# A local-attention stage with other work on GpSimd, TensorE, ScalarE and VectorE, and another order of issue

**Profiler page.** One profiled execution on the slowest core, in us unless ns is written; L12 is line 12 of the kernel. 1 busy time (PEld: TensorE's weight loads), 2 busy tenths in 40 slices (PEclk: granted clock), 3 DMA queues, 4 the chain that ended last, 5 costly groups with the idle time before them and its releaser, 6 DMA issues. The chain is left out here.

```text
span 508.9 us, 12380 instructions; the slowest of 8 cores (501.8 to 508.9 us)
## 1 busy us (share of the span) xinstructions
PE 422.7 (83%) x4480; PEld 292.7 (58%) x4480; DVE 319.9 (63%) x845; ACT 328.4 (65%) x981; POOL 154.2 (30%) x175
## 2 busy tenths in 40 slices
PE   8796589898988898889879897996799788866973
PEld 3365356666675676567656665675446554743651
DVE  2762688578858785888488758852263537454642
ACT  2543268978896988789878878895234245644430
POOL 1010157544644473447254734640000000000000
PEclk9798789999999999999999999999599999988895
DMA  5897000411041103121211100010000000000000
GB/s 148 279 285 229 1 1 22 147 43 48 23 146 43 59 23 136 43 60 43 115 44 58 32 2 2 12 33 1 1 1 1 3 0 1 3 1 1 3 1 10
DMA packets 9227, 26.75 MB, mean 53 GB/s; under 512 B 1872, under 2 KB 5712, under 8 KB 8272
## 3 DMA queue, kind: packets, MB, share of 16 engines
q1 hardware_dynamic: 8592, 25.02, 15.7%
q10 hardware_dynamic: 576, 0.96, 0.7%
HBM read 22.69 MB, written 0.13 MB: 45 GB/s over the span
## 5 line engine op out<-in xcount | busy, mean ns | idle before, releaser
L1475 POOL TENSOR_TENSOR scratch<-scratch,l_rs 128x512 f32<-128x512 f32 x48 | 52.8, 1099 | 94.4 <-DVE l_rs L1528 94.4
L1463 POOL TENSOR_TENSOR scratch<-scratch 128x512 f32<-128x512 f32 x48 | 60.8, 1267 | 36.4 <-DVE scratch L1493 36.4
L1409 ACT ACTIVATE scratch<-banks,l_mn 128x128 f32<-128x128 f32 x192 | 67.6, 366 | 2.2 <-DVE l_mn L1522 1.5
L1248 PE MATMUL banks<-l_wa,l_y 128*128 128x512 f32 x96 | 54.8, 654 | 4.8 <-ACT scratch L1380 2.7
L760 DVE TENSOR_REDUCE x_mrow<-banks 128x2 f32<-128x512 f32 x64 | 40.5, 684 | 9.2 <-PE banks L631 8.6
L741 ACT ACTIVATE scratch<-banks 128x512 f32<-128x512 f32 x48 | 24.8, 603 | 31.7 <-PE banks L649 18.0
L1490 DVE TENSOR_TENSOR scratch<-banks,l_tab 128x512 f32<-128x512 f32 x48 | 33.1, 690 | 13.6 <-PE banks L1248 12.7
L1470 POOL TENSOR_TENSOR scratch<-scratch,l_rn 128x256 f32<-128x256 f32 x48 | 30.8, 641 | 34.7 <-DVE l_rn L1512 34.7
L1409 ACT ACTIVATION_READ_ACCUMULATOR scratch<-banks,l_mn 128x1 f32 x192 | 39.5, 206 | 0.0
L1265 PE MATMUL banks<-cf,scratch 128*128 128x128 f32 x192 | 29.7, 277 | 11.3 <-issue 11.3
L752 POOL TENSOR_SCALAR x<-x,gbo 128x256 f32<-128x256 f32 x2 | 1.8, 924 | 117.6 <-DVE gbo L795 117.6
(11 more groups left out here) (212 smaller groups left out, 928.9 us busy)
## 6 DMA issues: line engine op xcount, KB each, us to landing
l_wa<-in_wa SPq DMA_DIRECT2D x6, 1536.0 KB, 7.1
l_wf<-in_wf SPq DMA_DIRECT2D x6, 580.5 KB, 3.6
l_wa<-in_wa SPq DMA_DIRECT2D x6, 512.0 KB, 3.5
w<-in_w SPq DMA_DIRECT2D x1, 2752.0 KB, 13.7
l_vm<-scratch SPq DMA_DIRECT2D x24, 96.0 KB, 2.0
l_qkscale<-in_qkscale SPq DMA_DIRECT2D x1, 768.0 KB, 17.3
l_vm<-scratch SPq DMA_DIRECT2D x24, 32.0 KB, 1.9
cf<-in_cf ACTq DMA_DIRECT2D x1, 448.0 KB, 10.2
```

Of the source, the lines that this page charges most:

```text
L1248: pe.matmul(qk_bank, t.y[:, tile * P:(tile + 1) * P], weights(d)[:, n * BANK:(n + 1) * BANK], start=True, stop=True).then_inc(projected, 1)
L1409: ins = act.activation(t.pr[:, N % 2, x, :], r_bank[hh][:, c * P:(c + 1) * P], ACT.Exp, scale=-1.0, bias=t.mn[:, N % 2, x:x + 1], accum_ou ...
L1463: pool.tensor_tensor(qk, ta, tb, ALU.add).then_inc(rotated, 1)
L1475: pool.tensor_tensor(p, p, t.rs[:, N % 2, :].unsqueeze(2).broadcast_to([P, 4, P]), ALU.mult).then_inc(p_normed, 1)
```

**Starting point.**

| | before |
|---|---|
| median of three executions | 510.32 us (508.11 to 511.96) |
| the profiled execution | 511.58 us, span of its slowest core 508.9 us |
| PE, PEld | 422.7 us (83%), 292.7 us (58%) |
| DVE | 319.9 us (63%) |
| ACT | 328.4 us (65%) |
| POOL | 154.2 us (30%) |

**Reference program.**

```python
for i in range(DEPTH):                       # DEPTH = 6, HEADS = 16, DIM_HEAD = 64, WINDOW = 32
    x = attn_layer(shift_tokens(x), Wqkv[i], q_scale[i], k_scale[i], Wo[i]) + x
    x = ffn_layer(shift_tokens(x), ln_g[i], ln_b[i], W1[i], b1[i], W2[i], b2[i]) + x
def attn_layer(x, Wqkv, qs, ksc, Wo):
    q, k, v = split_heads(x @ Wqkv)
    q, k = l2norm(q) * qs, l2norm(k) * ksc
    q = q * cos * scale + rotate_half(q) * sin * scale
    k = k * cos / scale + rotate_half(k) * sin / scale
    sim = where(mask, -max, 8.0 * q @ k.T)   # own window and the one before
    return join_heads(softmax(sim) @ v) @ Wo
...
x = x + tanh(g_ffn[3]) * quantised_ffn(layernorm(x))   # last block: layernorm, scale by the largest, one product
```

**Patch.** In every step of the local transformer, the refinement of the inverse norms moves from DVE (three instructions) to POOL (four), and queries and keys are scaled by one instruction on POOL instead of one on DVE and one on POOL. The row minima are taken negated, and two new products on PE add them to the scores in PSUM (identity times the minima, broadcast along the row, in float32r). Then one exp covers all four score blocks, in place of four with bias and accumulated sum, and DVE sums the rows from SBUF. TIMETABLE is replaced by another one, with LAYER_TIME 923 in place of 974. In the last block, idle products (128x512 bf16, into an unused bank) stand between the real ones.

```diff
+            def add_minima(N, given):                    # PE
+                if N == 0:
+                    pe.wait_ge(ident_ready, 1)
+                pe.wait_ge(mins_ready, N + 1)
+                for hh in range(2):
+                    mm = pe.matmul(r_bank[hh].rearrange("p (c k) -> p c k", c=2), t.ident_r[:, :],
+                                   t.mn[:, N % 2, 2 * hh:2 * hh + 2].unsqueeze(2).broadcast_to([P, 2, P]),
+                                   start=False, stop=True, skip_group_check=True)
+                mm.then_inc(mins_added, 1)
...
             def exps(N, given):                          # ACT
-                act.wait_ge(mins_ready, N + 1)
+                act.wait_ge(mins_added, N + 1)
                 after(act, p_turned, N - 1)
-                after(act, recip_ready, N - 1)
-                for x in range(4):
-                    hh, c = divmod(x, 2)
-                    ins = act.activation(t.pr[:, N % 2, x, :], r_bank[hh][:, c * P:(c + 1) * P], ACT.Exp, scale=-1.0,
-                                         bias=t.mn[:, N % 2, x:x + 1], accum_out=t.ps[:, N % 2, x:x + 1])
-                ins.then_inc(exps_done, 1)
+                after(act, probs_summed, N - 1)
+                act.activation(t.pr[:, N % 2, :, :].rearrange("p (h c) k -> p h (c k)", h=2), g.ps[:, 2:4, 0:SEQ],
+                               ACT.Exp, scale=-1.0).then_inc(exps_done, 1)
...
-            def normalise_keys(N, given):                # POOL
+            def refine(N, given):                        # POOL
+                r, n2, w = t.rn[:, N % 2, :], t.n2[:, N % 2, :], t.nw[:, N % 2, :]
+                pool.wait_ge(guess, N + 1)
+                pool.tensor_tensor(w, r, r, ALU.mult).then_inc(refined, 1)
+                pool.wait_ge(refined, 3 * N + 1)
+                pool.tensor_tensor(w, w, n2, ALU.mult).then_inc(refined, 1)
+                pool.wait_ge(refined, 3 * N + 2)
+                pool.tensor_scalar(w, w, -0.5, 1.5, ALU.mult, ALU.add).then_inc(refined, 1)
+                pool.wait_ge(refined, 3 * N + 3)
+                pool.tensor_tensor(r, r, w, ALU.mult).then_inc(rn_ready, 1)
+            def normalise(N, given):                     # POOL
                 pool.wait_ge(rn_ready, N + 1)
                 pool.wait_ge(rotated, N + 1)
-                k = t.qk[:, N % 2, GQ:].rearrange("p (h k) -> p h k", k=LHD)
-                pool.tensor_tensor(k, k, t.rn[:, N % 2, 4:].unsqueeze(2).broadcast_to([P, 4, LHD]), ALU.mult).then_inc(k_normed, 1)
+                qk = t.qk[:, N % 2, :].rearrange("p (h k) -> p h k", k=LHD)
+                pool.tensor_tensor(qk, qk, t.rn[:, N % 2, :].unsqueeze(2).broadcast_to([P, 8, LHD]), ALU.mult).then_inc(normed, 1)
...
-            def refine(N, given):                        # DVE: three instructions on 128x8
-            ...
-            def normalise_queries(N, given):             # DVE: one instruction on 128x256
-            ...
             def minima(N, given):                        # DVE
                 dve.wait_ge(rows_ready, N + 1)
+                after(dve, mins_added, N - 1)
                 dve.tensor_reduce(t.mn[:, N % 2, :].rearrange("p (h c) -> p h c", h=2),
-                                  g.ps[:, 2:4, 0:SEQ].rearrange("p h (c k) -> p h c k", c=2), AX.X, ALU.min).then_inc(mins_ready, 1)
+                                  g.ps[:, 2:4, 0:SEQ].rearrange("p h (c k) -> p h c k", c=2), AX.X, ALU.min, negate=True).then_inc(mins_ready, 1)
+            def sum_probs(N, given):                     # DVE
+                dve.wait_ge(exps_done, N + 1)
+                after(dve, recip_ready, N - 1)
+                dve.tensor_reduce(t.ps[:, N % 2, :], t.pr[:, N % 2, :, :], AX.X, ALU.add).then_inc(probs_summed, 1)
             def reciprocals(N, given):
-                dve.wait_ge(exps_done, N + 1)
+                dve.wait_ge(probs_summed, N + 1)
...
-LAYER_TIME = 974
+LAYER_TIME = 923
 TIMETABLE = {
...
 # last block
+            keep_warm(g, pe, 2)                          # ahead of the transposes
...
+            keep_warm(g, pe, 1)                          # ahead of the product that spreads the largest
...
+            keep_warm(g, pe, 2)                          # ahead of the last product
...
-                norm(g.x[:, :], to_y, sides=[weights])
-                norm(g.y[:, :], to_y, "eps3", scale=g.vec("gamma"), shift=g.vec("beta"))
+                norm(g.x[:, :], to_y, sides=[weights], warm=(2, 4))
+                norm(g.y[:, :], to_y, "eps3", scale=g.vec("gamma"), shift=g.vec("beta"), warm=(3, 4))
```

More of the change, by code:

```diff
@@ new lines @@
+    "gather": (-166, -68, 20, 99, 295, 393, 481, 560),
+    "project": (455, 514, 619, 674, 844, 948, 982, 1059),
+    "values": (474, 571, 656, 796, 954, 1044, 1150, 1266),
+    "make_tables": (530, 531),
+    "rotate": (534, 598, 769, 849, 930, 1061, 1151, 1249),
+    "reload_qkv": (92, 553),
+    "rope": (557, 619, 673, 807, 928, 981, 1087, 1144),
+    "square": (562, 693, 760, 839, 937, 1053, 1084, 1186),
+    "refine": (564, 651, 775, 868, 975, 1075, 1153, 1258),
+    "sum_squares": (582, 628, 762, 822, 980, 1005, 1138, 1220),
@@ new lines @@
+    "normalise": (585, 668, 848, 915, 981, 1117, 1218, 1281),
+    "copy_values": (619, 699, 749, 933, 1022, 1094, 1160, 1251),
+    "turn": (635, 689, 798, 908, 984, 1079, 1212, 1346),
+    "norms": (662, 703, 781, 855, 1006, 1063, 1111, 1228),
+    "rows": (671, 783, 906, 967, 1058, 1192, 1290, 1349),
+    "copy_turned": (706, 818, 895, 960, 1074, 1113, 1231, 1412),
+    "add_minima": (746, 830, 939, 1032, 1124, 1257, 1319, 1374),
+    "minima": (768, 863, 977, 1018, 1141, 1219, 1324, 1415),
@@ new lines @@
+    "project_shift": (768,),
+    "sum_probs": (816, 908, 986, 1124, 1199, 1251, 1362, 1452),
+    "reciprocals": (821, 911, 987, 1131, 1201, 1296, 1368, 1467),
+    "exps": (829, 872, 975, 1083, 1135, 1235, 1393, 1430),
+    "reload_wo": (374, 835),
+    "turn_probs": (841, 955, 1042, 1135, 1265, 1339, 1377, 1390),
+    "normalise_probs": (859, 919, 1049, 1150, 1233, 1318, 1320, 1358),
+    "fold_shift": (896,),
+    "copy_probs": (916, 1038, 1095, 1159, 1280, 1407, 1438, 1508),
+    "sum_values": (938, 979, 1080, 1208, 1292, 1362, 1381, 1469),
@@ new lines @@
+    "copy_out": (955, 1067, 1129, 1204, 1347, 1452, 1468, 1597),
+    "project_back": (1004, 1062, 1229, 1240, 1347, 1388, 1484, 1485),
+    "reload_ffn": (607, 1068),
+    "add_attention": (1235, 1588),
+    "ffn_square": (1268, 1658),
+    "center": (1277, 1574),
+    "inverse_root": (1285, 1698),
+    "mean_square": (1291, 1596),
+    "pairs": (1348, 1704),
+    "scale": (1351, 1735),
+    "down": (1372, 1750),
+    "gates": (1399, 1749),
+    "gelus": (1414, 1773),
+    "update": (1426, 1804),
@@ L1125, in __init__ @@
         self.vm = sb("l_vm", [P, INNER], F32)
-        self.mn, self.ps, self.rs = (sb(n, [P, 2, 4], F32) for n in ("l_mn", "l_ps", "l_rs"))
+        self.mn, self.ident_r = sb("l_mn", [P, 2, 4], F32R), sb("l_ident_r", [P, P], F32R)
+        self.ps, self.rs = (sb(n, [P, 2, 4], F32) for n in ("l_ps", "l_rs"))
         self.o = sb("l_o", [P, 2, 2, P], F32)
@@ L1159, in local_transformer @@
     tables, projected, roped, squared, sq_reduced, n2_ready = map(s, ("tables", "projected", "roped", "squared", "sq_reduced", "n2_ready"))
-    ln_done, guess, refined, rn_ready, rotated, k_normed, q_normed = map(s, ("ln_done", "guess", "refined", "rn_ready", "rotated", "k_normed", "q_normed"))
+    ln_done, guess, refined, rn_ready, rotated, normed = map(s, ("ln_done", "guess", "refined", "rn_ready", "rotated", "normed"))
     v_filled, v_copied, gathered, turned, t_copied = map(s, ("v_filled", "v_copied", "gathered", "turned", "t_copied"))
-    rows_ready, mins_ready, exps_done, recip_ready = map(s, ("rows_ready", "mins_ready", "exps_done", "recip_ready"))
+    rows_ready, mins_ready, mins_added, exps_done, probs_summed, recip_ready = map(s, ("rows_ready", "mins_ready", "mins_added", "exps_done", "probs_summed", "recip_ready"))
     p_normed, p_turned, p_copied, values_summed, o_copied = map(s, ("p_normed", "p_turned", "p_copied", "values_summed", "o_copied"))
@@ L1167, in local_transformer @@
     shift_filled, folded = g.sem("f_shift_filled"), g.sem("f_folded")
+    ident_ready = g.sem("l_ident_ready")
     pair_filled, gelu_done, gated, f_summed, updated = map(s, ("pair_filled", "gelu_done", "gated", "summed", "updated"))
@@ L1260, in turn @@
             def turn(N, given):
-                pe.wait_ge(k_normed, N + 1)
-                pe.wait_ge(q_normed, N + 1)
+                pe.wait_ge(normed, N + 1)
                 after(pe, t_copied, N)
@@ L1370, in down @@
                 mm.then_inc(f_summed, 1)
-            run((project, values, turn, rows, turn_probs, sum_values, project_back, project_shift, center, mean_square, pairs, down))
+            run((project, values, turn, rows, add_minima, turn_probs, sum_values, project_back, project_shift, center, mean_square, pairs, down))
         @block.scalar
```

(17 more changed lines are left out.)

**Estimate beforehand.** No engine alone was taken to set the pace: four in-order engines hand steps on, with PE busiest and POOL becoming as full. 510 - 8 (six layers) - 1 (last block) = 501 us, range 489 to 515.

**Outcome.** Run time went down by 3.3%.

| | before | after |
|---|---|---|
| median of four executions | 510.14 us | 493.75 us |
| ratio (95% interval) | | 0.9668 (0.9625 to 0.9711) |
| the profiled execution, span of its slowest core | 511.58 us, 508.9 us | 494.01 us, 492.2 us |

What follows compares the result with a forecast made beforehand.

Steps and rivals of the forecast that it cites:

- one layer lasts about 39 us: Local transformer: one layer was taken as about 39 us, with PE busy 35.1, DVE 32.8, ACT 32.6, POOL 22.7 us.
- POOL's 36 us: Local transformer: POOL's load after the change, 4.5 us a step or 36 us a layer, with the tables on top.
- PE (37.5 us): Local transformer: PE's load after the change, about 37.5 us a layer, with 2.4 us added by two products a step.
- only 1.3 us of gain: Local transformer: a layer was expected to take 37.7 us, 1.3 less, or 8 us over six layers.
- ACT, 13.5 us a layer freed: Local transformer: one 0.61 us exp replaces 2.30 us of exps and accumulator reads, freeing 1.7 us a step, 13.5 a layer.
- Most of ACT's gain is not cashed: Local transformer: POOL as full as PE and refinement on a step's path were to leave a layer only 1.3 us shorter.
- DVE counted as even: Local transformer: DVE loses four short instructions and gains a reduction, counted as no net change.
- PE, 0.3 us a step more: Local transformer: two added 256-column products on PE, estimated at 0.3 us a step, 2.4 us a layer.
- POOL, 4.5 us a step: Local transformer: POOL's step grows from 3.03 to 4.5 us through joint scaling and four tiny refinements.
- the feared way to a slower kernel: Local transformer: POOL sets the pace, 41 us a layer and 521 us in all; slower by over 1% had chance 0.22.
- The last block, 1 us: Last block: products take 1.19 us where 0.67 was possible; idle products there should give back about 1 us.

**Why the prediction was right in direction and short in size.**

The main cause of the 16.4 us (510.14 to 493.75 us, ratio 0.9668) is that the change takes work of ACT, and then of DVE, off the chain that paces a layer of the local transformer: a layer shrank from 48.6 to 45.4 us, and the whole stage from 306.2 to 289.2 us. With the four exps alone put back the layer took 49.9 us and the kernel 521.6 us, slower than before; with refinement and scaling of queries alone put back on DVE 47.7 us and 505.0 us. An idle copy on ACT in each step, 1.7 us a layer, cost the old kernel 1.0 us a layer and the new one 0.4 us. That shows ACT on the pace before and mostly off it after, with no change of order in either pair. For DVE's part there is no such pair: it rests on the run with refinement and scaling put back, and on the chain followed in the traces.

The operations and the order share the gain and don't add up. The new operations in the old order took 503.7 us and 47.6 us a layer; the old operations in the new order 526.0 us and 50.2 us a layer at full clock. So the order is a cost to the old operations and worth some 10 us (2.2 us a layer) to the new ones. The runs that put a part back kept an order that was made for the full change, and how much of their loss is the order's was not separated.

Step by step:

- **The forecast:** 501 us, in a range of 489 to 515, faster by over 1% as the likeliest. 493.75 us lies inside, but the gain was 16.4 us and not 9.
- **The step that failed: "one layer lasts about 39 us".** A stretch of 39 us had been cut from the trace, and it held neither all the steps nor all the feed-forward work of a layer. Between a tile's updates a layer takes 48.6 us, in which PE was busy for 43.0, ACT for 41.2, DVE for 37.1 and POOL for 25.2 us. Six times 39 is 234 us, where the stage takes 306.2. The loads that were set against it, POOL's 36 us above all, were for all eight steps. So POOL and PE (37.5 us) seemed to fill the layer, and only 1.3 us of gain was left. In fact POOL is busy for 33.9 of 45.4 us, and the layer gained 3.2 us. The forecast put the layer just above PE's load; with the layer's true 43.0 us of PE and the 2.4 us that were added to it, the same way gives 45.4 us, which is what was measured. Part of that would have been luck, since PE's busy time rose by only 1.5 us and 0.9 us of idle time stayed.
- **ACT, 13.5 us a layer freed: too much.** The term added the accumulator's reads to the exps, but they run under the next exp. Four exps started about 0.34 us apart, so 1.4 us for the group, one takes 0.60 us, and ACT's busy time fell by 6.1 us a layer, from 41.2 to 35.1.
- **"Most of ACT's gain is not cashed": half right.** Of 6.1 us, 3.2 us came out of the layer. Followed back through the trace, the old kernel's chain held four or five of a layer's eight groups of exps, the new one's one.
- **DVE counted as even: missed.** It fell from 37.1 to 33.7 us a layer. Two of the three small refinements averaged 0.37 and 0.30 us before, since 17 of the 96 waited for a POOL instruction and took 1.05 to 1.27 us in place of 0.16 or 0.17. With 0.16 and 0.17 us where nothing held them, that is 48 x (0.21 + 0.14), 17 us over six layers. The Trainium skill, page "SBUF — State Buffer", section "SBUF: two separate sides", says that DVE instructions with two SBUF inputs and GpSimd instructions that read SBUF take turns under an exclusive lock for a whole instruction; by that rule refinements that start beside a POOL instruction had to stall, and the trace agrees with its 1.27 us against 0.17. In the run that put refinement and scaling of queries back on DVE in the new order, the small instructions took 0.16 to 0.17 us, and POOL's 128x256 scaling rose from 0.64 to 0.82 us instead.
- **PE, 0.3 us a step more: too small for the products, too large for the layer.** The two products were busy for 0.48 us a step (22.9 us in 48 steps), 3.8 us a layer, yet PE's busy time rose by 1.5 us a layer where 2.4 us were estimated, to 98% of the layer; where the rest went was not followed. PE is no hard limit there: with two products of each step issued twice, 1.8 us more of its work a layer cost 0.7 us. The Trainium skill, page "Perfetto Trace Analysis", section "Identifying the Most-Contended Engine", says that the matmul busy share is not a good measure of how close TensorE is to roofline, since matmuls are pipelined. This trace agrees as far as it goes: at 98% busy, PE took in six tenths of the added work without a longer layer.
- **POOL, 4.5 us a step: right.** Rounds without a gap start every 4.36 us. POOL does pace a part of each layer now (with an idle instruction of 128x8 on POOL in each step, 0.8 of the 1.3 us added were paid), as the feared way to a slower kernel had it (POOL pacing all eight steps, a layer of 41 us), but for four steps of a layer of 45.4 us.
- **The last block, 1 us: right.** 14.08 us became 13.25 us. A product of 128x256 that had taken 1.19 us took 0.84 us, and the last one 0.70 us in place of 1.22. With the idle products between them the mean granted clock of the block rose from 0.55 to 0.87.

**What to carry to other kernels.**

Measure the period of a repeating stage between two records of the same instruction before any load is held against it; a round window of the span may hold fewer steps than a period. Its shares were not far off here (PE 90% against 88% of the true layer, ACT 84 and 85%, DVE 84 and 76%, POOL 58 and 52%); what went wrong was to hold eight steps' work against its length. Records of one engine may overlap, so the price of a group is read from start to start, not from the sum of durations. Where no engine is full, a small idle instruction on one engine, without a change of order, shows within a few tenths of a microsecond whether that engine is on the pace; its busy share does not: before, PE was the busier (43.0 us of 48.6, ACT 41.2), and the layer paid 0.25 us of 1.8 for PE and 1.0 of 1.7 for ACT.

**What the runs showed of the hardware.**

- Four instructions of 128x8 on POOL that depend on each other take 0.20 us each and start 0.28 us apart; DVE's three took 0.15 to 0.17 us and started 0.20 us apart when nothing held them. POOL's products of 128x128 took 0.41 us, so a sixteenth of the elements still took half the time.
- POOL's scaling by a broadcast factor over 128x512 takes 1.04 us, its addition of two full operands of that size 1.27 us.
- Two products of 128x256 in float32r, which add the minima to what PSUM holds, take 0.49 us together at full clock, beside 0.39 us for two of bf16.
